# Causal mask by two small matmuls on TensorE in place of selections on GpSimd, with new pacing of the expert stage

### What does this kernel compute?

```python
k = _layernorm(einsum(x, Wk).reshape(B, T, HEADS, 8), kln_g, kln_b) * E ** (-0.25)   # q alike
dot = jnp.einsum('bihd,bjhd->bhij', q, k)
causal = jnp.triu(jnp.ones((T, T), dtype=bool), k=1)
att = jax.nn.softmax(jnp.where(causal, -jnp.inf, dot), axis=-1)
out = jnp.einsum('bhij,bjhd->bihd', att, v).reshape(B, T, E)
x = _layernorm(x + jnp.einsum('bte,fe->btf', out, Wo) + bo)
...
probs = jax.nn.sigmoid(x @ router_w.T + expert_bias)
top_w, top_idx = jax.lax.top_k(probs, 8)              # of 160 experts
top_w = top_w / (top_w.sum(-1, keepdims=True) + 1e-9) * 2.5
h1 = silu(einsum('th,eih->eti', x, w_gate)) * combine.T[:, :, None]
routed = einsum('eti,ehi->th', h1, w_down)
shared = silu(x @ w_gate_shared.T) @ w_down_shared.T
x = _layernorm(x + routed + shared)
```

### Which lines change?

GpSimd's selections go. The scores of a diagonal block get the mask from two matmuls with the selecting matrices that were there already (`pick`) and a new constant `later`, made once of the constants `C_BEFORE` and `C_ID`: a large negative number where the key is later than the query. The value matmuls wait for the exponentials alone. GpSimd's scatters stand at other places in a unit, eight in the last unit, and it copies the values of the next unit but one at the unit's last tile. In the expert stage VectorE copies 6 pages and ScalarE 2 in every second step after the first batch; the pieces of the sums start at step 50 and lie 41 steps to 40 pieces; the root and the scaling of the second layernorm, and the stores of the output, come later in order.

```diff
@@ -913,6 +913,8 @@
         pick = sb("pick", [P, 2, P], BF16)
         causal = sb("causal", [P, P], BF16)
 
+        later = sb("later", [P, P], BF16)
+
         ps_top = [ps(f"ps_top{n}", [P, CH])[:, :] for n in range(BANKS)]
         ps_s = [ps(f"ps_s{n}", [P, CH])[:, :] for n in range(BANKS)]
         ps_o = ps("ps_o", [P, CH])
@@ -930,7 +932,7 @@
         guard_loaded = [sem(f"guard_loaded{g}") for g in range(GROUPS)]
         scores = sem("scores")
         prob_ready = sem("prob_ready")
-        masked = sem("masked")
+        later_marked = sem("later_marked")
         bias_made = sem("bias_made")
         prob_used = sem("prob_used")
         o_kept = sem("o_kept")
@@ -940,7 +942,7 @@
         O_FREE = 1
         GUARDS = 2 * GH * 16
         m_ = route.m
-        FILLS = 2 + 1 + 6
+        FILLS = 2 + 1 + 6 + 3
 
 
 
@@ -956,8 +958,6 @@
         NG = len(groups)
         first_key = [CT * c for c in range(CPB)]
         last_key = [(CT if c == 0 else CT * c) - 1 for c in range(CPB)]
-        masked_before = [sum(j >= CT * c for c, j in groups[:m]) for m in range(NG + 1)]
-        NM = masked_before[-1]
         RING = PROBS // GH
 
         def columns(m):
@@ -994,7 +994,7 @@
         K_RANK = {8: (0, 0), 10: (0, 1), 17: (1, 0), 19: (1, 1)}
         K_PACK, K_SORT = {12: (0, 0), 14: (0, 1), 21: (1, 0), 24: (1, 1)}, {13: (0, 0), 15: (0, 1), 22: (1, 0), 25: (1, 1)}
         K_ROWS = {16: 0, 27: 1}
-        K_SCATTER = (0, 1, 4, 5, 12, 13, 16, 17, *range(24, 38))
+        K_SCATTER = (*range(7), 12, 13, 14, 16, 17, *range(24, 38))
 
         def chunk_beside(b, g):
             return CPB * (b - 1) + g if b and g < CPB else None
@@ -1032,7 +1032,8 @@
         rows_at = {c: k for k, c in K_ROWS.items()}
         for b in range(1, BATCH):
             for g in range(GROUPS):
-                for k in K_SCATTER:
+
+                for k in K_SCATTER[:8] if (b, g) == (BATCH - 1, GROUPS - 1) else K_SCATTER:
                     chunks = CPB if g == 3 else sum(k > rows_at[c] + 1 for c in range(CPB)) if g == 2 else 0
                     if n < CT * TOPK * (CPB * (b - 1) + chunks):
                         scatter_at[b, g, k] = n
@@ -1106,6 +1107,7 @@
             for n in range(2):
                 pool.memset(v_now[n][:, :, :], 0.0).then_inc(v_staged, 1)
             pool.memset(causal[:, HALF:], NEG).then_inc(consts_ready, 1)
+            pool.memset(later[:, 0:HALF], NEG).then_inc(consts_ready, 1)
             pool.memset(zeros[:, :], 0.0).then_inc(consts_ready, 1)
             pool.memset(m_.minus[:, :], -1.0).then_inc(m_.moe_consts, 1)
             pool.memset(m_.power[:, :], -0.5).then_inc(m_.moe_consts, 1)
@@ -1121,24 +1123,15 @@
             for u in range(2):
                 pool.tensor_copy(v_now[u][:, :, 0:GH * VW], v_all[:, u, :, :]).then_inc(v_staged, 1)
 
-            def mask_values(u, m):
-                s.wait_freed(pool, ("s", u, through[m] - 1))
-                apart(pool, passed)
-                now = prob[:, GH * m % PROBS:GH * m % PROBS + GH, 0:P]
-                pool.affine_select(now, now, [[0, GH], [1, P]], ALU.is_ge, 0.0, base=0, channel_multiplier=-1).then_inc(masked, 1)
-
             def unit(b, g, last):
                 u = attention_unit(b, g)
                 for k in range(NE):
-                    for m, (c, j) in enumerate(groups):
-                        if j >= CT * c and through[m] - 1 == k:
-                            mask_values(u, m)
+                    if k == NE - 1 and not (last and g >= GROUPS - 2):
+                        stage_v(u + 2, g % 2)
                     if b and g < 2 and k == K_ROOT:
                         route.take_root(pool, chunk_beside(b, g))
                     if (b, g, k) in scatter_at:
                         route.scatter(pool, scatter_at[b, g, k])
-                if not (last and g >= GROUPS - 2):
-                    stage_v(u + 2, g % 2)
                 if g >= 2:
                     route.add_bias(pool, CPB * b + g - 2)
 
@@ -1309,6 +1302,10 @@
                                       cst[other, C_ID:C_ID + P].rearrange("p (o i) -> p o i", o=2)[:, ::-1, :]).then_inc(consts_ready, 1)
                 nc.vector.tensor_copy(causal[rows, 0:HALF], cst[rows, C_MQ + HALF * r:C_MQ + HALF * (r + 1)]
                                       ).then_inc(consts_ready, 1)
+                nc.vector.tensor_tensor(later[rows, HALF:], cst[rows, C_BEFORE + HALF * r:C_BEFORE + HALF * (r + 1)],
+                                        cst[rows, C_ID + HALF * r:C_ID + HALF * (r + 1)], ALU.add).then_inc(later_marked, 1)
+                dve.wait_ge(later_marked, r + 1)
+                nc.vector.tensor_scalar(later[rows, HALF:], later[rows, HALF:], -NEG, NEG, ALU.mult, ALU.add).then_inc(consts_ready, 1)
 
             rest = [key[:, 0:EXPERTS] for key in m_.key]
             part = m_.x1T.bitcast(BF16)[:, 0:EXPERTS]
@@ -1373,19 +1370,21 @@
                 half = slice(HALF * (heads[0] % 2), HALF * (heads[0] % 2) + HROWS)
 
                 s.wait_free(pe, ("s", u, k))
+                rows = slice(HALF * (heads[0] % 2), HALF * (heads[0] % 2) + HALF)
                 for at, h in enumerate(heads):
                     done = nc.tensor.matmul(bank[:, at * n:(at + 1) * n], k6[g][half, h // 2, j * P:(j + 1) * P],
-                                            q6[g][half, h // 2, (c + 1) * CH - n:(c + 1) * CH], start=True, stop=True)
+                                            q6[g][half, h // 2, (c + 1) * CH - n:(c + 1) * CH], start=True, stop=j < CT * c)
+                    if j >= CT * c:
+                        nc.tensor.matmul(bank[:, at * n:at * n + P], pick[rows, 1, :], later[rows, :], start=False, stop=False)
+                        done = nc.tensor.matmul(bank[:, at * n:at * n + HALF], pick[rows, 0, :], later[rows, HALF:],
+                                                start=False, stop=True)
                 done.then_inc(scores, 1)
 
             def add_values(g, u, m):
 
                 c, j = groups[m]
                 n = columns(m)
-                if j >= CT * c:
-                    pe.wait_ge(masked, NM * u + masked_before[m + 1])
-                else:
-                    s.wait_freed(pe, ("s", u, through[m] - 1))
+                s.wait_freed(pe, ("s", u, through[m] - 1))
                 if j == first_key[c]:
 
                     pe.wait_ge(o_kept, CPB * u + c + 1)
@@ -1556,8 +1555,8 @@
         owns = [sum(step[0] == "own" for step in steps[:n]) for n in range(NS + 1)]
         XG, Y, WST = len(xg), len(y), len(w_st)
         AHEAD = XG - 1
-        ACT_PAGES = 1
-        DVE_PAGES = PAGES - ACT_PAGES
+
+        dve_pages = [PAGES - 1 if n < B_STEPS or n % 2 else PAGES - 2 for n in range(NS)]
 
         xg_loaded = [sem(f"xg_loaded{n}") for n in range(XG)]
         xg_turned = sem("xg_turned")
@@ -1583,16 +1582,15 @@
 
 
         PIECES = 5
-        pieces_at = [[] for _ in range(NS + 10)]
+        pieces_at = [[] for _ in range(NS + 30)]
         for at in range((TILES - KT) * PIECES):
-            b, i = at // (KT * PIECES), at % (KT * PIECES)
-            pieces_at[B_STEPS * (b + 1) + 9 + i * B_STEPS // (KT * PIECES)].append((at // PIECES, at % PIECES))
+            pieces_at[B_STEPS + 12 + at * (B_STEPS + 3) // (KT * PIECES)].append((at // PIECES, at % PIECES))
         own_at = {}
         for n, pieces in enumerate(pieces_at):
             for t_, piece in pieces:
                 if t_ % CT == 0 and piece == 0:
                     own_at[n - 4] = t_ // CT
-        out_at = {n + 12: c for n, c in own_at.items() if c}
+        out_at = {n + 24: c for n, c in own_at.items() if c}
 
         def made(eng, n):
             if steps[n][0] == "own":
@@ -1671,9 +1669,12 @@
                     store_out(out_at[n] - 1)
             for n in range(NS - 2, NS):
                 store(n)
-            for c in C:
-                load_own(c)
-            for c in range(C[0] - 1, CHUNKS):
+            in_loop = sum(n < NS for n in out_at)
+            for c in range(in_loop, C[0] - 2):
+                store_out(c)
+            load_own(C[0])
+            load_own(C[1])
+            for c in range(C[0] - 2, CHUNKS):
                 store_out(c)
             for n in range(2 * CPB):
                 sp.wait_ge(out_stored[n], 16 * (CHUNKS // (2 * CPB)))
@@ -1708,7 +1709,7 @@
                     for n in range(Y):
                         pool.wait_ge(y_stored[n], 16 * len(range(n, last, Y)))
                 gather(t)
-                if t % CT == 0 and t:
+                if t % CT == 2 and t > CT:
                     take_root2(t // CT - 1)
             take_root2(CHUNKS - 1)
             for c in range(CHUNKS):
@@ -1716,7 +1717,7 @@
 
         @block.scalar
         def _(act):
-            expert_of = act.alloc_register("late_expert")
+            experts_of = [act.alloc_register(f"late_expert{q}") for q in range(2)]
 
             def keep_w(n):
                 turned, of = ps_w[n % 2], slice(n * W_EXP, (n + 1) * W_EXP)
```

(20 more changed lines are left out.)

### What did one profiled run look like?

The page is one execution under the profiler, slowest core; times in us unless marked ns, Lnnn a source line. Parts: engine busy times, 40 slices in busy tenths (PEclk is TensorE's granted clock), DMA queues, the critical chain, the costliest instruction groups (busy, mean ns, idle before and its releaser), DMA issues. The chain is left out here.

```text
span 1258.4 us, 30847 instructions
## 1 busy us (share of the span) xinstructions
PE 945.1 (75%) x10577; PEld 529.4 (42%) x10577; DVE 855.4 (68%) x2641; ACT 696.6 (55%) x1486; POOL 653.3 (52%) x735
## 2 busy tenths in 40 slices
PE   6726999998999889999896487899888687786000
PEld 3302444443443443344431165667666565564000
DVE  1767888778898788877881054675786786876323
ACT  3630466666556556565655367787766575675000
POOL 5100121221158761777527567761776766767775
PEclk9975699999989899898997789999988898999555
DMA  4672233333314343432334078897877797886211
GB/s 137 218 226 100 85 107 106 115 131 114 106 49 162 141 143 106 135 131 101 135 112 137 32 199 213 276 297 267 282 263 250 233 294 214 276 277 209 72 50 54
DMA packets 152821, 206.23 MB, mean 164 GB/s; under 512 B 44791, under 2 KB 76253, under 8 KB 152669
## 3 DMA queue, kind: packets, MB, share of 16 engines
q1 hardware_dynamic: 134876, 166.50, 40.6%
q0 software_dynamic: 17792, 37.78, 9.9%
HBM read 89.64 MB, written 114.30 MB: 162 GB/s over the span
## 5 line engine op out<-in xcount | busy, mean ns | idle before, releaser
L1223 DVE TENSOR_REDUCE top<-ps_top 128x1 f32<-128x512 f32 (+1 forms) x512 | 305.7, 650 | 69.2 <-PE ps_top L1360 51.1
L1170 ACT ACTIVATE prob<-ps_s 128x512 f32<-128x512 f32 (+1 forms) x512 | 260.9, 577 | 133.3 <-PE ps_s L1377 84.8
L1687 POOL DMA_INDIRECT rows<-expert_out,idx x256 | 261.8, 1023 | 114.6 <-issue 74.8
L597 POOL DMA_INDIRECT expert_in<-x_ring,idx x256 | 249.9, 976 | 82.1 <-issue 68.0
L1360 PE MATMUL ps_top<-k,q 56*128 56x512 bf16 (+3 forms) x768 | 230.3, 358 | 45.3 <-DVEq L1330 31.2
L1808 DVE TENSOR_SCALAR late<-w_all 128x192 f32 x1008 | 206.2, 273 | 73.9 <-issue 51.4
L1377 PE MATMUL ps_s<-q,k 56*128 56x512 bf16 (+3 forms) x768 | 203.8, 346 | 10.1 <-ACT prob L1170 4.2
L1393 PE MATMUL ps_o<-prob,v_now 128*32 128x512 f32 (+3 forms) x1536 | 176.9, 534 | 21.9 <-POOL prob L1128 16.8
L1128 POOL TENSOR_SCALAR_AFFINE_SELECT prob<-prob 128x512 f32<-128x512 f32 x128 | 81.5, 648 | 186.2 <-ACT prob L1170 127.6
L1977 PE MATMUL bank<-late 128*64 128x64 f32 x2304 | 105.8, 238 | 48.6 <-DVE late L1808 40.6
L2007 PE MATMUL bank<-cst,xg 128*128 128x128 f32 x608 | 106.5, 300 | 25.5 <-DMA xg<-expert_in 21.9
(11 more groups left out here) (221 smaller groups left out, 1233.6 us busy)
## 6 DMA issues: line engine op xcount, KB each, us to landing
expert_in<-zeros SPq DMA_DIRECT2D x16, 2304.0 KB, 10.9
xg<-expert_in SPq DMA_DIRECT2D x144, 256.0 KB
expert_out<-y SPq DMA_DIRECT2D x144, 256.0 KB
q<-q_split SPq DMA_DIRECT2D x32, 224.0 KB
k<-k_split SPq DMA_DIRECT2D x32, 224.0 KB
expert_in<-x_ring,idx POOLq DMA_INDIRECT x256, 2.2
rows<-expert_out,idx POOLq DMA_INDIRECT x256
q_split<-part SPq DMA_DIRECT2D x8, 384.0 KB, 2.6
```

The source lines that it names most:

```text
L597: pool.indirect_dma_start(m.xs[c // CPB], bass.IndirectOffsetOnAxis(ap=m.idx[:, t, k:k + 1], axis=0), m.x1_ring[:, c % (2 * CPB), t % CT, ...
L1170: act.activation(prob[:, slot + heads[0], 0:n], bank[:, 0:n], ACT.Exp).then_inc(prob_ready, 1)
L1223: nc.vector.reduce_max(top[:, heads[0], cols[0]:cols[0] + 1], scored, AX.X).then_inc(top_taken, 1)
L1687: pool.indirect_dma_start(rows[t % 3][:, k, :], None, m.ys[t // KT], bass.IndirectOffsetOnAxis(ap=m.idx[:, t, k:k + 1], axis=0)).then_inc( ...
```

### How long did it take before?

| what | before |
|---|---|
| median of three executions | 1261.31 us |
| profiled execution, its span | 1260.1 us, 1258.4 us |
| PE, DVE, ACT, POOL busy | 945.1, 855.4, 696.6, 653.3 us |
| PE, DVE, ACT, POOL busy from 250 to 400 us (attention) | 136.66, 127.66, 94.42, 54.98 us |
| the same from 900 to 1160 us (expert steps) | 201.27, 201.00, 168.72, 185.26 us |
| the same from 1160 to 1258 us (after the last step) | 0.08, 30.28, 0.75, 67.46 us |

### What happened to the run time?

The kernel now needs 3.1% less time.

The kernel after the change takes 1225.21 us (median of four, 1221.96 to 1226.06) where the one before took 1263.25 us beside it; the ratio is 0.9691, with a 95% interval of 0.9656 to 0.9726. That is 38 us less, and the forecast was 17 us less.

What follows compares the result with a forecast made beforehand. The prediction took TensorE to bound attention (busy 136.66 of 150 us), then the expert steps, then GpSimd's gathers alone. Its terms, 23 - 17 - 20 - 6 + 3 = -17 us, gave 1244 us, between 1215 and 1275 us.

Steps and rivals of the forecast that it cites:

- The mask pairs add 23 us to attention and the removed waits for GpSimd save 17: Attention units: 512 pairs are about 45 us, half counted, +23 us; value matmuls' wait for GpSimd's selection goes, -17 us.
- Scatters that the last unit leaves over run before they are needed: End of attention: scatters left over by the last unit run before they are needed; no time given in the sum.
- Giving ScalarE a second page and spreading the sums saves 20 us in the steps, later roots and sums 6, and the tail costs 3: Expert steps: half the gate matmuls' 40.6 us wait, -20; fewer waits for stored rows, -6; later last gathers, +3 us.
- The rival: Attention and expert steps: all 45 us show, ScalarE limits, steps gain only 5 us; about 1285 us; slower had chance 0.20.

### Why the forecast had the direction right and less than half of the size

**The main cause.** The end hangs on GpSimd's queue: in every kernel measured, it comes 11.3 to 11.5 us behind GpSimd's last gather. The change starts these gathers 12.1 us earlier (862.2 against 874.3 us) and runs them in 22.4 us less (350.2 against 372.6 us), together 34.5 of the 34.6 us between the two profiled executions. Four kernels, each with one more part of the change than the one before it, add up to it in their medians. With the mask matmuls alone in place of the selections the kernel took 1246.5 us, 16 us less than the kernel before beside it. With the root of the second layernorm moved behind later gathers as well, and its scaling and the stores of the output with it, it took 1235.7 us (11 us less). With the new places of GpSimd's scatters and of its copy of the values, and ScalarE's second page, it took 1225.3 us (10 us less; the second page alone is worth about 2). The new pacing of the sums makes it the kernel after the change, at 1225.2 us (nothing). The size of the root's step is the least certain, since the intervals of the two ratios overlap there; taken back alone from the kernel after, the old place of the root cost 15 us (1240.2 us).

**"The mask pairs add 23 us to attention and the removed waits for GpSimd save 17": the net of +6 us was near the +0.5 us measured, but by other ways.** The price of the pairs was about right, 1.4 us a unit. A unit of the first sequence, where GpSimd has no scatters and TensorE waits for no selection, took 28.8 us before the change and 30.1 us with its 32 pairs, both at the full granted clock. That is 1.3 us, the same as between two units in which the clock fell (30.3 and 31.6 us), and half of what 192 columns a pair cost at 0.22 us for 512. The forecast halved the sum because the pairs would hide in waits; the traces show the pairs beside other work. Score matmuls run two at a time, each on half of the rows (in the trace before, two that start at 333.30 us are over after 0.39 us), and the matmuls of a pair do so too. TensorE after the change, at a granted clock of 0.50 (the lower level, 1.2 GHz):

```profile
430.47 0.31 PE L1378 MATMUL ps_s<-later,pick 64*128 64x128 bf16 x1
...
430.57 0.26 PE L1379 MATMUL ps_s<-later,pick 64*128 64x64 bf16 x1
...
430.70 0.60 PE L1357 MATMUL ps_top<-k,q 56*128 56x512 bf16 x1
...
430.77 0.51 PE L1375 MATMUL ps_s<-q,k 56*128 56x384 bf16 x1
```

A pair's second matmul begins 0.1 us behind its first, and two score matmuls of 512 and 384 columns begin 0.07 us apart where one alone lasts 0.51 us or more. The Trainium skill, "TensorEngine Tiling (Array Packing)", section "Key Properties", says that different tiles of the array can load weights and multiply in parallel; the trace agrees, with those 0.07 us.

**The granted clock paid part of it back, and the forecast had no term for it.** A unit in which the clock falls for some us takes 1.5 us longer, with pairs or without. Units of one kind, before the change (the first two lines), with the mask matmuls alone, and after the change: length, busy time of PE, PEld, DVE, ACT and POOL, then the granted clock, DMA share and GB/s.

```profile
173.44:202.25 28.81, 27.57 (x273) 11.96 (x272) 24.38 (x48) 20.83 (x46) 5.42 (x9) 1.00 0.35 116
202.25:232.57 30.32, 29.04 (x273) 12.30 (x272) 24.56 (x48) 20.91 (x46) 6.60 (x10) 0.94 0.35 119
```

```profile
208.25:238.33 30.08, 29.25 (x339) 14.38 (x336) 24.40 (x48) 21.12 (x45) 1.62 (x2) 1.00 0.36 122
```

```profile
205.19:236.83 31.64, 30.81 (x339) 14.87 (x336) 24.50 (x48) 21.23 (x46) 1.64 (x2) 0.95 0.34 115
```

Over the fifteen units behind the first the granted clock was 0.94 before the change, 0.98 with the mask matmuls alone and 0.97 after it. These units took 531.1, 518.4 and 529.9 us. So with the mask matmuls alone attention was 12.8 us shorter, in spite of the pairs: by the clock, and by the waits for selections that were gone. How much each gave is open, since the clock was also low behind waits of TensorE: after one of 5.03 us it was 0.50 from 429.5 to 431.6 us in the kernel after. In the last unit, where TensorE had waited 7.0 us for one selection, both came together: 32.5 us at 0.79 before, 23.7 us at 1.00 after.

**What hid that attention had gained.** The last unit took 23.7 us in place of 32.5 us, since its value matmuls no longer stand behind selections that stand behind scatters. With the mask matmuls alone attention ended at 696.5 us. In the full change that is given back in the units before: units 4 to 14 (the first unit is 0) took 414.3 us after the change and 404.4 us with the mask matmuls alone. All five kernels with the new places of the scatters took 413.6 to 419.8 us there, both with the old places and mask matmuls 404.4 and 405.1 us. One such unit, 43.9 us long in place of 37.1 us, shows the chain: seven scatters stand ahead of the first layernorm's root, VectorE waits for it, and TensorE waits for VectorE. Unit 4, which has this root and no scatters, took 37.1 us in every kernel with the mask matmuls. Timeline of the kernel after the change:

```profile
424.48 0.97 POOL L597 DMA_INDIRECT expert_in<-x_ring,idx  x1 [0.30 <-issue]
425.48 0.25 POOL L585 TENSOR_SCALAR var<-mv 128x4 f32<-128x4 f32 x1
425.82 1.04 POOL L587 TENSOR_TENSOR rstd<-var,power 128x4 f32<-128x4 f32 x1
426.90 0.60 DVE L726 TENSOR_SCALAR x_ring<-late,mv,rstd 128x128 f32<-128x128 f32 x2 [3.93 <-POOL rstd L587]
...
429.13 1.11 PE L624 MATMUL ps_s<-cst,x_ring 128*128 128x128 f32 x4 [5.03 <-DVE x_ring L726]
```

**"Scatters that the last unit leaves over run before they are needed": the step that failed.** It is true, and the sum had no term for what GpSimd's queue cost where it had stood. All engines wait for each other at the end of attention, and GpSimd came last: ScalarE stood idle 16.8 us there before the change and 1.7 us after. The boundary was worth 15.1 us in the traces and was forecast at nothing, and that is most of the miss (the spans differ by 34.6 us where 17 were forecast). The next stage began at 721.9 us before the change and at 707.3 us after. Taking the selections out of the queue had moved it to 711.8 us already. Of the new places the last unit's limit of eight is what matters: without it the next stage began at 731.7 us, ScalarE stood 20.2 us, and the kernel took 1242.1 us.

**"Giving ScalarE a second page and spreading the sums saves 20 us in the steps, later roots and sums 6, and the tail costs 3": the net was right, the reasons were not.** Steps 38 to 151 became 34.9 us shorter and the time behind them 13.5 us longer, 21.4 us net where the forecast had 23. But the page split gave next to nothing: without it the kernel took 1227.1 us, and TensorE's wait for copied weights was 15.1 us against 12.4 us. The forecast read the 40.6 us wait of the gate matmuls as VectorE having too many copies; it was VectorE standing at a fixed place for rows that GpSimd had gathered late. In steps 38 to 151 VectorE waited 21.1 us for such rows before the change and 1.1 us after. With the old pacing of the sums put back it waited 14.5 us, and TensorE's wait for copies was 32.1 us. That pacing cost the steps 18.3 us and gave 11.2 us back behind them: 1225.3 us, nothing in all. The root behind later gathers was priced with the later sums at 6 us together, and its place alone measured 15 us in the kernel after. That the net of these terms came out near is luck. Part of the shorter steps is the clock again: at 0.97 in place of 0.92 TensorE was busy 215.5 us in place of 228.2 us for the same matmuls; whether the clock rose because the waits were gone isn't shown apart from them.

**The shorter steps also changed what sets the end.** Before the change GpSimd waited 1.8 us for the last step's stores before it gathered the last eight tiles, so queue and steps were level. After it these gathers begin 23 us behind the start of step 151 (1130.5 against 1107.4 us), in place of 10 us, with no such wait: from there on only the queue counts.

**The rival said that all 45 us of the pairs would show and ScalarE would become the limit.** Neither happened: the fifteen units behind the first took 529.9 us in place of 531.1 us, and ScalarE was busy 161.92 of 210 us in the expert steps. Its 1285 us was also a little high by its own terms: with the others kept it makes 45 - 17 - 5 - 6 + 3 = 20 us more, 1281 us.

### What carries over to other kernels?

Ask which engine's queue the kernel ends on, and then for every wait inside that queue, however cheap the instruction behind it: a root of a microsecond that waits for the newest data stops all the gathers behind it, and two places later its waits fell from 24.0 us to 4.8 us. At a boundary where all engines meet, move the last engine's work over the boundary, as long as it isn't needed soon; and when a stage's wait names the engine that feeds it, look first at what that engine itself stood waiting for, before taking work off it. A stage that becomes shorter is worth nothing if the queue that ends last isn't shorter too. And compare the lengths of two stretches only with their granted clocks beside them: three units with the pairs look 0.9 us longer than without (90.3 against 89.4 us), but at one clock it is 1.3 us for each.

### What did the runs show of the hardware?

- Small 64-row matmuls beside matmuls on the other half of the rows cost half of their columns: 1.3 us for 32 pairs at the full granted clock (28.8 against 30.1 us a unit), where 192 columns a pair, one behind the other at 0.22 us for 512, would make 2.6 us. In longer units at the full clock it was 0.4 to 1.1 us, net of what the missing selections may have given.
- A short fall of the granted clock, to 0.94 or 0.95 in the mean of a unit, cost a unit 1.5 us (30.3 against 28.8 us without the pairs, 31.6 against 30.1 us with them).
- The boundary opens late behind GpSimd. Where GpSimd was last, or level with the last, the first work of the next stage began 10.8 to 11.1 us after the start of its last scatter (711.1 to 721.9 us before the change, 701.1 to 711.8, 695.8 to 706.5 and 720.6 to 731.7 us in the experiments). Only 2.3 us of that is the scatter and an addition behind it; the last 8.1 to 8.8 us show no instruction on any engine. In the kernel after, where GpSimd had been done 15 us before, only the last 0.3 us show none. What GpSimd does in those 8 us the traces don't show.
- A gather takes GpSimd 0.94 us and a scatter 0.96 us in the median (up to 2.9 us), and it is 0.30 us to the next: 10.0 us for the 8 gathers of a tile at best. The Trainium skill, "DMA: Bandwidth & Descriptors", section "SWDGE vs HWDGE vs iDMA", says that for indirect DMAs software on GpSimd computes the descriptors; the trace agrees as far as it can, since GpSimd is busy for 0.94 us or more with each.
